# A two-layer transformer block on eight cores: a separate zero-padded down tile for each expert's last 64 channels

### What does this kernel compute?

```python
x = layernorm(x + attention0(x))            # x: (4, 512, 128), 16 query heads, 4 kv heads
x = layernorm(x + experts(x))
x = layernorm(x + attention1(x))
x = layernorm(x + ffn1(x))

def experts(x):                             # E = 4 usable experts, H = 704 channels, top 2
    cw = top2_softmax_weights(x @ gate_w.T)
    h = silu(einsum('td,edh->teh', x, w1)) * einsum('td,edh->teh', x, w3)
    y = einsum('teh,ehd->ted', h, w2)
    return einsum('te,ted->td', cw, y)
```

### Which lines change?

The down weights get their own list of tiles: 24 in place of 22, one for every pair of an up tile and an expert. A tile for a rest holds 64 rows of the expert's weights and 64 rows of zeros, so that its product runs over all 128 rows of the shared hidden tile. The loads of the down weights are cut anew. `yT` takes the memory of `low`, which only the first projections use. The four order lists are written anew; of them only the lines around the points named later are shown.

```diff
-DOWNS = [(n, half, *part) for n, (half, m) in enumerate(UPS) for part in TILE_PARTS[m]]
+DOWN_TILES = [(m, *part) for m in range(NM) for part in TILE_PARTS[m]]
+ND = len(DOWN_TILES)
+DOWNS = [(n, half, e, d) for n, (half, m) in enumerate(UPS) for d, (at, e, _, _) in enumerate(DOWN_TILES) if at == m]
...
+LAST_DOWNS = [d for d, (_, e, _, _) in enumerate(DOWN_TILES) if e == E - 1]
...
-LOADS = [(w, m0, m1) for m0, m1 in zip(TILE_CUTS, TILE_CUTS[1:]) for w in range(3)]
+DOWN_CUTS = (0, 6, 12, 18, ND)
+LOADS = [(w, cuts[n], cuts[n + 1]) for n in range(len(TILE_CUTS) - 1) for w, cuts in enumerate((TILE_CUTS, TILE_CUTS, DOWN_CUTS))]
...
 PE_ORDER = """
...
-    x3_turn:0 down:38-39 ffn_up:0 down:40-41 up:43 down:42-44 y_turn:6 down:45-47 ffn_down:0 warm:22 own_turn:1
...
+    down:36-38 up:40-41 x3_turn:0 up:42 down:39-41 ffn_up:0 up:43 down:42-46 y_turn:6 down:47 ffn_down:0 warm:22
...
 DVE_ORDER = """
-    stack:0-7 maxima:0-1 stack:8-9 maxima:2-16 values_out:0 maxima:17-27 divide:0 maxima:28-34 divide:1 z_variance:0
...
+    stack:0-6 maxima:0-1 stack:7 maxima:2-10 stack:8-9 maxima:11-12 values_out:0 maxima:13-28 divide:0 maxima:29-34
...
-        down_hi = sb("down_hi", [P, NM, D], FP32R)
-        down_lo = sb("down_lo", [P, NM, D], FP32R)
-        down_last = sb("down_last", [P, len(LAST_TILES), D])
+        down_hi = sb("down_hi", [P, ND, D], FP32R)
+        down_lo = sb("down_lo", [P, ND, D], FP32R)
+        down_last = sb("down_last", [P, len(LAST_DOWNS), D])
...
-        yT = sb("yT", [P, N_Y, HALF])
+        yT = low[:].bitcast(FP32)
...
-                i, half, e, first, end = DOWNS[d]
-                m, n, here = UPS[i][1], i % N_HID, slice(first, end)
+                i, half, e, tile = DOWNS[d]
+                n = i % N_HID
...
-                        last = mm(ps[:, Y_BANK, cols(t)], hid[here, n, cols(t)], down_last[here, LAST_TILES.index(m), :],
+                        last = mm(ps[:, Y_BANK, cols(t)], hid[:, n, cols(t)], down_last[:, LAST_DOWNS.index(tile), :],
...
-                    pe.wait_ge(raw_used, load_of(2, m) + 1)
+                    pe.wait_ge(raw_used, load_of(2, tile) + 1)
                     pe.wait_ge(pool_hidlo, i + 1)
-                    split3(ps[:, Y_BANK, 0:HALF], down_hi[here, m, :], down_lo[here, m, :], hid_hi[here, n, :],
-                           hid_lo[here, n, :], start=start, stop=stop).then_inc(pe_down, 1)
+                    split3(ps[:, Y_BANK, 0:HALF], down_hi[:, tile, :], down_lo[:, tile, :], hid_hi[:, n, :],
+                           hid_lo[:, n, :], start=start, stop=stop).then_inc(pe_down, 1)
...
+def down_tiles(w):
+
+    out = np.zeros((ND, P, D), w.dtype)
+    for d, (m, e, first, end) in enumerate(DOWN_TILES):
+        k0 = FIRST_OF[m] if len(TILE_PARTS[m]) == 1 else FULL * P
+        out[d, first:end] = w[e, k0:k0 + end - first]
+    return out
```

More of the change, by code:

```diff
@@ L135 @@
 PE_ORDER = """
[L136 to L145, removed]
@@ L146 @@
-    down:18-20 up:22-25 gate:1 up:26-27 down:21-22 y_turn:2 down:23 up:28-29 down:24-25 up:30-31 y_turn:3 down:26-27
-    up:32-33 down:28 up:34 down:29 own_turn:0 x2_turn:0 y_turn:4 down:30 masks1:0 queries1:0 up:35 scores1:0
-    down:31-33 values1:0 down:34-35 up:36 probs1_turn:0 up:37 attend1:0 down:36-37 up:38-39 y_turn:5 up:40-42
-    x3_turn:0 down:38-39 ffn_up:0 down:40-41 up:43 down:42-44 y_turn:6 down:45-47 ffn_down:0 warm:22 own_turn:1
-    x2_turn:1 queries1:1 masks1:1 scores1:1 warm:19 values1:1 probs1_turn:1 warm:9 attend1:1 warm:25 x3_turn:1 warm:3
@@ L151 @@
-    ffn_up:1 warm:47 ffn_down:1
+    stack_in:5-7 max_scores:0-8 stack_in:8-9 max_scores:9-11 max_rows:0 values_in:0 max_scores:12-13 unit:0
+    max_scores:14-15 unit:1 max_scores:16 unit:2 max_rows:1 max_scores:17 unit:3-4 max_scores:18-20 unit:5-6
+    max_scores:21-23 unit:7-8 values:0 max_scores:24-25 unit:9 max_scores:26 unit:10 max_scores:27-28 unit:11
+    max_scores:29-30 heads_back:0 max_scores:31-32 max_rows:3 values:1-2 unit:12-13 max_scores:33-34 heads_back:1
+    unit:14-15 max_scores:35-36 unit:16-17 max_scores:37 unit:18 max_scores:38 unit:19 max_scores:39 unit:20
@@ new lines @@
+    max_scores:40 z_turn:0 max_scores:41 unit:21 max_scores:42 unit:22 project:0 max_scores:43 unit:23 values:3-4
+    unit:24-25 x1_turn:0 values:5 unit:26-27 up:0-1 weights1:0 values:6 max_rows:2 up:2 heads_back:3 unit:28-29 gate:0
+    down:0 unit:30-31 up:3 unit:32-33 down:1 up:4 unit:34 down:2 unit:35 up:5 unit:36 up:6 z_turn:1 values:7 up:7-8
+    project:1 unit:37-38 down:3-5 unit:39 up:9-10 values:8-9 up:11-12 y_turn:0 heads_back:2 down:6-8 up:13-14
+    down:9-10 up:15 down:11 z_turn:2 up:16-17 down:12 project:2 up:18 y_turn:1 up:19 down:13 x1_turn:1 up:20-21
@@ new lines @@
+    down:14 x1_turn:2 down:15-17 up:22-23 down:18-19 gate:1 down:20 up:24 down:21-23 y_turn:2 up:25-28 down:24
+    y_turn:3 up:29-30 down:25-26 up:31-32 x2_turn:0 own_turn:0 up:33-34 down:27-29 queries1:0 up:35 y_turn:4 masks1:0
+    scores1:0 down:30-31 up:36 down:32 up:37 down:33-35 values1:0 probs1_turn:0 up:38 attend1:0 up:39 y_turn:5
+    down:36-38 up:40-41 x3_turn:0 up:42 down:39-41 ffn_up:0 up:43 down:42-46 y_turn:6 down:47 ffn_down:0 warm:22
+    masks1:1 own_turn:1 x2_turn:1 queries1:1 scores1:1 warm:19 values1:1 probs1_turn:1 warm:9 attend1:1 warm:25
@@ L152 @@
+    x3_turn:1 warm:3 ffn_up:1 warm:47 ffn_down:1
 """
 ACT_ORDER = """
[L154 to L167, removed]
@@ L168 @@
-    v1_out:1 load_sines:1 x3T_out:1 angle:2-3 sine:2-3 rectify:2-3
+    low_part:5-7 keys_out:4-5 weight_high:0-3 keys_out:6-7 first_part:0 weight_high:4 low_part:8-9 weight_high:5-6
+    rows_in:0 exp:0 first_part:1 exp:1-2 rows_in:1 exp:3-7 weight_high:7 exp:8-9 uT_out:0 exp:10 first_part:3 exp:11
+    weight_high:8 rows_in:3 weight_high:9 uT_out:1 exp:12-20 zT_out:0 exp:21-23 weight_high:10 exp:24 x1_high:0 exp:25
+    weight_high:11 x1T_out:0 exp:26-27 tanh_out:0 first_part:2 wqk1_out:0 tanh_out:1 hidden_high:0 uT_out:3 rows_in:2
@@ new lines @@
+    hidden_high:1 exp:28 tanh_out:2 exp:29-31 hidden_high:2 tanh_out:3 exp:32-33 tanh_out:4 exp:34 hidden_high:3
+    tanh_out:5 gate_tanh:0 hidden_high:4 tanh_out:6 zT_out:1 exp:35-36 hidden_high:5-6 tanh_out:7-8 exp:37-39
+    hidden_high:7 tanh_out:9 hidden_high:8 tanh_out:10 yT_out:0 uT_out:2 tanh_out:11-12 hidden_high:9-10
+    tanh_out:13-14 hidden_high:11-13 tanh_out:15 yT_out:1 zT_out:2 hidden_high:14 tanh_out:16-18 hidden_high:15
+    tanh_out:19 hidden_high:16 x1_high:1 tanh_out:20 x1T_out:1 hidden_high:17 tanh_out:21 x1_high:2 x1T_out:2 yT_out:2
@@ new lines @@
+    hidden_high:18-20 tanh_out:22 hidden_high:21 tanh_out:23-25 hidden_high:22 yT_out:3 tanh_out:26 hidden_high:23
+    tanh_out:27-28 hidden_high:24 tanh_out:29-30 hidden_high:25-29 tanh_out:31-32 gate_tanh:1 phase_sines:0
+    tanh_out:33 x2T_out:0 tanh_out:34 hidden_high:30-31 yT_out:4 hidden_high:32-33 tanh_out:35-36 load_sines:0
+    probs1:0 hidden_high:34-35 v1_out:0 yT_out:5 tanh_out:37 hidden_high:36 tanh_out:38 hidden_high:37 tanh_out:39
+    hidden_high:38 tanh_out:40-42 x3T_out:0 yT_out:6 angle:0-1 tanh_out:43 sine:0-1 rectify:0-1 x2T_out:1 load_exps:1
@@ L169 @@
+    probs1:1 v1_out:1 load_sines:1 x3T_out:1 angle:2-3 sine:2-3 rectify:2-3
 """
 DVE_ORDER = """
-    stack:0-7 maxima:0-1 stack:8-9 maxima:2-16 values_out:0 maxima:17-27 divide:0 maxima:28-34 divide:1 z_variance:0
-    maxima:35-36 z_out:0 maxima:37-39 residual:0 x1_out:0 maxima:40-43 x1_low:0 hidden:0-1 divide:3 z_variance:1
-    hidden:2 logits_out:0 z_out:1 choose:0 hidden:3-6 mixture:0 hidden:7-8 residual:1 hidden:9-13 divide:2
-    z_variance:2 hidden:14-15 z_out:2 y_sum:0 hidden:16 x1_out:1 hidden:17 residual:2 hidden:18 y_sum:1 hidden:19
@@ L175 @@
[L175 to L179, removed]
@@ L180 @@
-    activate:2-3 residual4:1 y_out_rows:0-1
+    stack:0-6 maxima:0-1 stack:7 maxima:2-10 stack:8-9 maxima:11-12 values_out:0 maxima:13-28 divide:0 maxima:29-34
+    divide:1 z_variance:0 maxima:35-37 z_out:0 maxima:38-41 residual:0 x1_out:0 maxima:42-43 x1_low:0 hidden:0-1
+    divide:3 z_variance:1 logits_out:0 hidden:2 choose:0 hidden:3-4 z_out:1 hidden:5-6 mixture:0 hidden:7-8 residual:1
+    hidden:9-10 y_sum:0 hidden:11-12 divide:2 z_variance:2 hidden:13-14 z_out:2 hidden:15 x1_out:1 hidden:16-17
@@ new lines @@
+    residual:2 y_sum:1 hidden:18-19 x1_low:1 x1_out:2 hidden:20-21 x1_low:2 angles:0 logits_out:1 hidden:22-23 picks:0
+    hidden:24 choose:1 hidden:25 y_sum:2 hidden:26-27 y_sum:3 x2_variance:0 hidden:28-29 x2_out:0 hidden:30-32
+    own_turned:0 mixture:1 hidden:33 angles:1 queries1_out:0 hidden:34 maxima1:0 own_rows:0 y_sum:4 hidden:35
+    probs1_out:0 hidden:36 residual3:0 hidden:37-38 x3_out:0 hidden:39-40 y_sum:5 hidden:41-42 wrap:0-1 activate:0-1
+    hidden:43 y_sum:6-7 x2_variance:1 x2_out:1 residual4:0 own_turned:1 queries1_out:1 own_rows:1 maxima1:1
@@ L181 @@
+    probs1_out:1 residual3:1 x3_out:1 wrap:2-3 activate:2-3 residual4:1 y_out_rows:0-1
 """
 POOL_ORDER = """
```

(10 more changed lines are left out.)

### What did one profiled run look like?

How to read it: one execution, slowest core, us unless ns; L and a number is a source line. 1 busy time by engine, 2 the same in 40 slices (tenths; PEclk the granted TensorE clock), 3 DMA queues, 4 the chain that set the end, 5 groups by cost and what they waited for, 6 DMA issues and landing times.

```text
span 139.0 us, 3045 instructions; the slowest of 8 cores (137.4 to 139.0 us)
## 1 busy us (share of the span) xinstructions
PE 128.6 (93%) x977; PEld 103.0 (74%) x977; DVE 92.7 (67%) x291; ACT 93.9 (68%) x226; POOL 73.2 (53%) x121
## 2 busy tenths in 40 slices
PE   6689989999999999999999999999999999697870
PEld 6467757464555388968699989999899989477850
DVE  2049999996496858679158756789657487356352
ACT  4198987866868969998957656483797695143540
POOL 7632898457921085993998953456552700201201
PEclk9999999999999999999999999999999999999999
DMA  4789777100491000000000000000000000000001
GB/s 75 176 241 294 265 191 158 73 5 2 119 320 75 0 0 5 0 0 0 0 5 2 0 2 0 5 0 0 5 0 0 0 2 7 0 0 5 0 0 38
DMA packets 4127, 7.19 MB, mean 52 GB/s; under 512 B 720, under 2 KB 1936, under 8 KB 4112
## 3 DMA queue, kind: packets, MB, share of 16 engines
q1 hardware_dynamic: 4112, 7.00, 17.8%
HBM read 6.87 MB, written 0.13 MB: 50 GB/s over the span
## 4 chain that ended last, share of the span: by engine, by line
PE 77%; issue 6%; DVE 5%; ACT 5%; DMA 3%; POOL 2%; POOLq 0%; SPq 0%; DVEq 0%; ACTq 0%
PE ps L693 13%; PE ps L695 11%; PE ps L694 11%; PE ps L769 8%; PE ps L782 7%; PE ps L743 6%; DMA wqk<-in_wqk 3%; PE ps L848 2%; ACT kstack L581 2%; PE ps L721 2%; PE ps L741 2%; PE ps L789 1%; POOL ln_root L459 1%; ACT low L526 1%; ACT up_hi L532 1%
## 5 line engine op out<-in xcount | busy, mean ns | idle before, releaser
L488 POOL TENSOR_TENSOR hid_lo<-hid,hid_hi 128x256 fp32r<-128x256 f32 x39 | 27.9, 741 | 18.5 <-ACT hid_hi L606 16.0
L1048 DVE TENSOR_REDUCE negmax<-ps 128x1 f32<-128x512 f32 (+3 forms) x44 | 25.2, 633 | 3.2 <-PE ps L743 3.0
L545 ACT ACTIVATE work<-ps 128x512 f32<-128x512 f32 x40 | 22.3, 600 | 6.1 <-PE ps L769 6.0
L693 PE MATMUL ps<-x_hi,up_hi 128*128 128x256 f32 x88 | 26.0, 295 | 0.1
L694 PE MATMUL ps<-x_lo,up_hi 128*128 128x256 f32 x88 | 24.7, 281 | 0.0
L695 PE MATMUL ps<-x_hi,up_lo 128*128 128x256 f32 x88 | 24.7, 281 | 0.0
L598 ACT ACTIVATE tanh<-ps 128x256 f32<-128x256 f32 x44 | 16.6, 387 | 10.4 <-PE ps L695 9.8
L459 POOL TENSOR_TENSOR ln_root<-ln_var,power 128x1 f32<-128x1 f32 (+1 forms) x12 | 7.2, 603 | 28.3 <-DVE ln_var L1000 28.3
L743 PE MATMUL ps<-kstack,qstack 128*128 128x128 f32 (+3 forms) x64 | 19.0, 382 | 0.0
L1131 DVE TENSOR_TENSOR hid<-tanh,ps 128x256 f32<-128x256 f32 x33 | 13.5, 418 | 8.3 <-ACT tanh L598 7.6
L693 PEld LDWEIGHTS ps<-x_hi,up_hi 128*128 128x128 f32 x88 | 16.6, 188 | 1.6 <-issue 1.1
(11 more groups left out here) (164 smaller groups left out, 262.2 us busy)
## 6 DMA issues: line engine op xcount, KB each, us to landing
raw<-in_up SPq DMA_DIRECT2D x4, 384.0 KB, 5.9
raw<-in_up SPq DMA_DIRECT2D x4, 320.0 KB, 4.6
raw<-in_down SPq DMA_DIRECT2D x2, 384.0 KB, 6.0
raw<-in_down SPq DMA_DIRECT2D x2, 320.0 KB, 5.0
f<-in_f SPq DMA_DIRECT2D x2, 256.0 KB, 5.6
raw<-in_mask SPq DMA_DIRECT2D x1, 384.0 KB, 6.2
down_last<-in_down SPq DMA_DIRECT2D x1, 384.0 KB, 6.8
xT<-in_xT SPq DMA_DIRECT2D x2, 128.0 KB, 3.3
```

What stands on the lines that cost most here:

```text
L488: gp.tensor_tensor(hid_lo[:, i % N_HID, :], hid[:, i % N_HID, :], hid_hi[:, i % N_HID, :].bitcast(FP32), ALU.subtract).then_inc(pool_hidlo, 1)
L545: sc.activation(work[:, n % NU, :], ps[:, EXACT_BANKS[n], :], ACT.Exp, scale=SCALE0).then_inc(act_exp, 1)
L693: mm(dst, hi, vhi, start=start, stop=False, skip_group_check=True)
L1048: ve.tensor_reduce(negmax[:, t, g0:g0 + hn, h], ps[:, MAX_BANKS[j], 0:hn * n].rearrange("p (g n) -> p g n", g=hn), axis=AX.X, op=ALU.max, ...
```

### What were the times without the change?

| what | before |
|---|---|
| time, median of 3 | 140.37 us (140.26 to 141.28) |
| the profiled execution: time / span of its slowest core | 140.7 us / 139.0 us |
| granted TensorE clock, mean of that core | 1.000 |
| busy: PE / DVE / ACT / POOL | 128.6 / 92.7 / 93.9 / 73.2 us |
| PE busy from 50 to 110 us | 59.9 of 60 us |
| DVE busy from 10 to 30 us | 19.55 of 20 us |
| longest single wait of PE in the list of waits | 1.3 us, for a DMA at the start |
| low part of the weights on POOL, 12 loads | 1696 ns mean for 128x640 |

### What happened to the run time?

Change in run time: +3.0%.

The kernel became slower: 144.88 us median (144.16 to 145.6) against 140.46 us, a ratio of 1.0302 (95% interval 1.0259 to 1.0345), or 4.2 us. Disturbed executions, in which one die ran longer at a lower clock than the other, are left out of the ratio, but the profiled execution of after is one (median clock of its dies 0.995 and 0.977), so what is read from it is shown again further down on another kernel with the same orders.

The account below looks back on a forecast made before the run. The prediction took TensorE to set the time from about 30 to 117 us. Its sum was 140.4 - 2.4 (half-row steps gone) + 0.2 (the end) = 138.2 us, range 136.6 to 140.2 us.

Parts of the forecast that it names:

- the step between products on all 128 rows and products on 64 rows: TensorE's matmul stream: starts 0.20 to 0.22 us apart around half products, 0.12 inside; padding saves 0.37 us per product.
- eight places: Seven half products with split operands and one plain fp32 place: at most 3.0 us, less 0.6, leaving 2.4 us saved.
- the price of the new order lists in the likeliest case: The sum added only 0.2 us, for the end of the kernel; moved steps in the first attention stood in the rival.
- The rival: First attention: moved VectorE stack and maxima steps or ScalarE weight splits make TensorE wait some 3 us; 141.5 us; slower 0.11.
- nearly all of it on the path: TensorE's stream, about 30 to 117 us: nearly all of the 2.4 us saved there was to shorten the kernel.
- TensorE being busy for 59.9 of 60 us with no wait worth a term: Between 50 and 110 us TensorE is nearly always busy, so shortening its matmul stream shortens the kernel.
- mostly beside TensorE: Two added down tiles: about 0.7 us more on GpSimd, less on ScalarE, both mostly hidden beside TensorE.
- The 0.2 us at the end: Seventh expert output's transposition moves behind all but one last down product; VectorE's last two sums come closer: 0.2 us added.

### Why was the prediction wrong?

The main cause of the 4.2 us is one pair of steps in the new order lists, not the padded tiles. VectorE's last two stack steps, which take query rows out of PSUM, were moved behind eleven maxima over the scores; TensorE, which needs the bank that they free, stands still for 1.4 to 1.5 us on every core, and on some cores its clock then falls to the lower level (a granted clock of 0.50) for 3 to 7 us. With only that pair put back in the changed kernel the ratio to before fell from 1.030 to 1.007; with only that pair moved in the kernel before, where it made pauses of 2.3 to 3.1 us, it rose to 1.032; with the standstill filled by products of zeros, and all else of the change in place, it was 1.013. So of the 4.2 us the half clock is worth about 2.4 and the pause itself about 1. For the pause the intervals of the two runs just overlap, but cores with a mean clock of 0.99 or more say the same: their median span was 139.4 us with the standstill filled and 138.4 us with the pair put back. The 0.9 us that are left stand mostly on single cores whose clock falls late, within 120 to 128 us in the profiled executions.

Point by point:

- The forecast said that the step between products on all 128 rows and products on 64 rows costs TensorE time. That held, but the term was too large for the lists of before. The forecast took 2.4 us for eight places; with the padded tiles and the old orders the matmul starts win 1.87 us, because two places win 0.36 us and the other six only 0.17 to 0.20 us. The Trainium skill's page "TensorEngine Tiling (Array Packing)", section "Tiling Modes", says that changing the tiling mode drains the engine. The trace agrees that such a change costs time: starts 0.20 to 0.22 us apart at it, and 0.12 us inside a stream of one kind.
- The step that decided the outcome was the price of the new order lists in the likeliest case: nothing but 0.2 us at the end. The new lists with the half tiles kept were slower than before by a ratio of 1.038, 5.4 us. The rival named the right place (moved stack steps, waits of TensorE in the first attention), but gave it 0.11 for slower and 141.5 us for waits of some 3 us. The wait was half as long, and the time was 3.4 us higher, because the clock's answer to a standstill was not in the price.
- The step that the saving is "nearly all of it on the path" failed with the old lists. It rested on TensorE being busy for 59.9 of 60 us with no wait worth a term. But the ends of matmuls are modelled, and a matmul drawn 0.28 us long covers a start to start of 0.12 us, so a busy row hides how tightly the other engines follow. With the padding alone and the old orders the kernel took 140.64 us, a ratio of 1.000: TensorE reached its next operands sooner and waited there for ScalarE and VectorE, which had not become faster. GpSimd had become slower: its split of 768 columns took 1.83 us where 640 took 1.56 us, and the layernorm root behind it came 0.28 us later. The forecast had put that split "mostly beside TensorE"; its 1.7 us for 640 columns was a mean over splits of 640 and of 768 columns.
- With the new orders the padding does help, and its 2.35 us lie close to the 2.4 us that were forecast: on cores with a mean clock of 0.99 or more the half tiles with the new orders span 141.45 us, the padded ones 139.1 us (medians; in the time of the slowest core the ratios to before are 1.038 and 1.030). The agreement is in part luck, as the starts win 3.1 us at the eight places in the new lists and 1.87 us in the old. So whether the saving reaches the end depends on the lists. Against the kernel before nothing of it shows even with the pair of steps put back (138.4 us on such cores, 138.1 us before): other waits of the new lists take it. Which ones was not isolated.
- The 0.2 us at the end, for the transposition behind more down products, fits in size: TensorE's wait for the second half's normalised rows was 0.76 to 0.79 us before and 0.87 to 1.1 us after. No run isolated it.

The Trainium skill's page "TensorE: Matmul & The Clock Gate", Part 1, says of the clock: "the default state is throttled, and activity releases the throttle." The runs agree on the direction: 25 products of zeros in the standstill, with nothing else made earlier, kept every core at the upper level there.

What stays open is the late fall of the clock. With TensorE's mask step and VectorE's order of steps in the second attention put back too, the kernel was no faster (142.26 us); the cause of the late fall was not isolated.

### What carries over to other kernels?

A row of TensorE that is busy throughout does not prove that TensorE sets the pace: lay the starts of two traces side by side, and look whether a saving in its stream turns into waits at the next steps whose operands come no earlier. Where a change has two parts, measure each with and without the other: the same padding was worth nothing with the old lists and 2.35 us, on cores at full clock, with the new ones. When a change brings new order lists, price each moved step by who waits for the bank or buffer that it frees. A new standstill of TensorE ahead of a dense stretch has two prices, its own length and the clock after it; filling it with idle products is a test of which of the two counts, and may be a cure.

### What did the runs show of the hardware that was not expected?

Nearly the same standstill on all eight cores (1.43 to 1.53 us) left the clock at 1.00 on five of them in that stretch and brought it to 0.50 on cores 0, 6 and 7 of the same execution, for about 3 us on two of them and 7 us on the third. With the half tiles and the same order lists, standstills of 1.43 to 1.54 us brought it down on one core of the eight. Standstills of 2.27 to 3.09 us in the same place were followed by half clock on all eight. Since the slowest core is the time, a fall on one core in eight costs as much as one on all: in the kernel with the stack steps put back, seven cores took 137.8 to 138.7 us, and the one whose clock fell to 0.61 and 0.53 between 122 and 126 us took 140.8 us.
